# Doing the first part of a spectrum's element-wise work per four channels inside the forward transforms

**Profiler page.** One profiled execution on the slowest core, in us unless ns is written; L12 is line 12 of the kernel. 1 busy time (PEld: TensorE's weight loads), 2 busy tenths in 40 slices (PEclk: granted clock), 3 DMA queues, 4 the chain that ended last, 5 costly groups with the idle time before them and its releaser, 6 DMA issues.

```text
span 11317.7 us, 233717 instructions
## 1 busy us (share of the span) xinstructions
PE 9567.6 (85%) x92418; PEld 7549.3 (67%) x92418; DVE 7851.2 (69%) x11724; ACT 6874.6 (61%) x9665; POOL 3115.4 (28%) x1551
## 2 busy tenths in 40 slices
PE   5888888888888888888888888888888888888887
PEld 4666666666666666666666666666666666666666
DVE  5677676676766767767767677676676776767765
ACT  4556665566655666656666556665566655666555
POOL 1222232232222322223223223232232222322223
PEclk8999999999999999999999999999999999999998
DMA  2101111011111011110111101111011111011100
GB/s 43 37 20 25 37 38 37 22 23 37 38 36 28 16 37 38 37 35 15 33 37 38 36 22 24 36 38 36 23 23 37 38 37 29 15 37 38 37 22 22
DMA packets 1695783, 354.73 MB, mean 31 GB/s; under 512 B 1626000, under 2 KB 1629072, under 8 KB 1694608
## 3 DMA queue, kind: packets, MB, share of 16 engines
q1 hardware_dynamic: 1620880, 204.08, 10.5%
q10 hardware_dynamic: 73728, 134.25, 3.2%
HBM read 136.80 MB, written 134.22 MB: 24 GB/s over the span
## 4 chain that ended last, share of the span: by engine, by line
issue 34%; PE 26%; DVE 19%; POOL 10%; ACT 7%; SPq 2%; DMA 1%; ACTq 1%; DVEq 0%; POOLq 0%
POOL pr L1474 6%; PE large L731 5%; PE large L811 4%; PE large L575 3%; DVE mx L1284 3%; DVE qm L1311 2%; PE large L723 2%; PE large L659 2%; DVE bn L1183 2%; PE small L703 1%; PE large L663 1%; DVE g L1353 1%; PE large L586 1%; ACT ks L955 1%; DVE planes L1234 1%
## 5 line engine op out<-in xcount | busy, mean ns | idle before, releaser
L1474 POOL TENSOR_TENSOR pr<-pr 128x1024 bf16<-128x1024 f32 x1024 | 1997.5, 1951 | 6044.7 <-ACT pr L1020 6024.9
L731 PE MATMUL large<-qm,ks 128*128 128x256 f32 x8192 | 2374.6, 441 | 86.6 <-issue 79.0
L731 PEld LDWEIGHTS large<-qm,ks 128*128 128x128 f32 x8192 | 1758.2, 226 | 357.9 <-issue 101.6
L1020 ACT ACTIVATE pr<-large 128x1024 f32<-128x1024 f32 x1024 | 1048.9, 1024 | 1075.0 <-PE large L740 1061.1
L679 PE MATMUL large<-ks,qm 128*128 128x128 bf16 x8192 | 719.9, 254 | 956.2 <-ACT qm L967 598.6
L1284 DVE TENSOR_REDUCE mx<-large 128x16 f32<-128x1024 f32 x1024 | 1206.5, 1220 | 392.9 <-PE large L679 383.2
L679 PEld LDWEIGHTS large<-ks,qm 128*128 128x128 bf16 x8192 | 624.8, 114 | 988.2 <-issue 987.4
L1311 DVE TENSOR_SCALAR qm<-large,q_scale,q_bias 64x512 f32<-64x512 f32 x1024 | 779.1, 798 | 556.4 <-PE large L740 423.4
L575 PE MATMUL large<-qp,conv_w 128*128 128x512 bf16 x4608 | 1045.1, 381 | 14.7 <-DVE qp L1205 14.7
L703 PE MATMUL small<-vt,pr 128*128 128x34 bf16 x32768 | 986.3, 178 | 37.6 <-POOL pr L1474 37.1
L703 PEld LDWEIGHTS small<-vt,pr 128*128 128x128 bf16 x32768 | 934.1, 97 | 107.0 <-issue 49.3
(11 more groups left out here) (142 smaller groups left out, 18586.5 us busy)
## 6 DMA issues: line engine op xcount, KB each, us to landing
gfo<-x SPq DMA_DIRECT2D x512, 256.0 KB, 3.3
out<-planes ACTq DMA_DIRECT2D x512, 256.0 KB, 2.2
vt<-vs SPq DMA_DIRECT2D x2048, 32.0 KB, 2.9
qm<-pos_t SPq DMA_DIRECT2D x16, 64.0 KB
ks<-c_eye SPq DMA_DIRECT2D x16, 32.0 KB
xt<-L_conv_W SPq DMA_DIRECT2D x2, 144.0 KB
inv_h<-c_inv_h SPq DMA_DIRECT2D x1, 128.0 KB
w_p<-proj_t SPq DMA_DIRECT2D x8, 2.0 KB
```

What stands on the lines that cost most here:

```text
L731: nc.tensor.matmul(p[:, a * 256:(a + 1) * 256], ks[:, u % 2, 4 * s + a, :], qm[:, u % 2, 4 * s + a, :], start=a % 2 == 0, stop=False, skip ...
L1020: act(pr[:, s, :, :], slots.get("st", 2 * u + s)[:, :].rearrange("p (a n) -> p a n", a=4), ACT.Exp)\
L1474: eng.tensor_tensor(w.bitcast(bf16)[:, 0::2], w, w.bitcast(bf16)[:, 1::2], ALU.subtract)\
```

**Timings so far.**

| what | value |
|---|---|
| time, median of 3 runs | 11315.66 us (11305.72 to 11330.54) |
| the profiled execution: time, span | 11319.53 us, 11317.7 us |
| busy, share of the span: PE / DVE / ACT / POOL | 85% / 69% / 61% / 28% |
| granted TensorE clock, mean | 0.927 |
| chain that ended last: issue / PE / DVE / POOL / ACT | 34% / 26% / 19% / 10% / 7% |

**Reference program.**

```python
fre = jnp.fft.rfft2(xc, axes=(-2, -1), norm='backward')
amp = jnp.abs(fre)
pha = jnp.angle(fre)
amp_fea = amp * cw(amp_w) + cw(amp_b)
pha_fea = pha * cw(pha_w) + cw(pha_b)
real = amp_fea * jnp.cos(pha_fea) + 1e-08
imag = amp_fea * jnp.sin(pha_fea) + 1e-08
out = jax.lax.complex(real, imag) + 1e-08
out = jnp.abs(jnp.fft.irfft2(out, s=(h, w), axes=(-2, -1), norm='backward'))
```

**Change tried.** The first part, four channels at a time, as the transforms deliver them.

As soon as ACT has copied a group of four channels (128 x 260 values of each plane) out of the forward transform, ACT squares that group, POOL sums it, and DVE makes sizes, maximum, minimum, order and reciprocal of it. The units keep the reciprocals of the groups 2 and 3 (units 0 and 1; groups 6 and 7 of the second half in units 9 and 10) and, in unit 0, the rest of group 3. The operations on 1040 values go from units 0, 1 and 9, and the reciprocals from units 2, 3, 10 and 11.

```diff
+        def part(p, k):
+            return p[:, 4 * (k % 4) * KW:4 * (k % 4 + 1) * KW]
...
# ScalarE, in forward()
+                        if g >= 4 * hf + 2:
+                            squares(g - 2, img)
                         if nxt and g == 3:
                             queries(1, img)
...
+                        if g == 4 * hf + 4:
+                            squares(g - 1, img)
...
+                def squares(k, img):
+                    re, im, a, b, c, e = plane
+                    if k == 0:
+                        for done in out_done:
+                            eng.wait_ge(done.sem, done.before(img, 64))
+                    eng.wait_ge(act_z.sem, act_z.now(img, k + 1))
+                    act(part(a, k), part(re, k), ACT.Square)
+                    act(part(b, k), part(im, k), ACT.Square).then_inc(ew_act.sem, 1)
...
# ScalarE, in spectrum()
-                    if t == 0:
...
-                        eng.wait_ge(act_z.sem, act_z.now(i, 4 * hf + 4))
-                        act(a, re, ACT.Square)
-                        act(b, im, ACT.Square).then_inc(ew_act.sem, 1)
...
# VectorE
+                def ratio(k, img, step):
+                    re, im, a, b, c, e = (part(p, k) for p in plane)
+                    if step == "sizes":
+                        eng.wait_ge(act_z.sem, act_z.now(img, k + 1))
...
+                        size(c, re)
+                        known(size(e, im), img)
+                    if step == "order":
+                        eng.wait_ge(dve_ratio.sem, dve_ratio.now(img, dve_ratio.made))
+                        eng.wait_ge(ew_pool.sem, ew_pool.now(img, 7 * (k // 4) + k % 4 + 1))
+                        known(v.tensor_tensor(b, c, e, ALU.max), img)
+                        eng.wait_ge(dve_ratio.sem, dve_ratio.now(img, dve_ratio.made))
+                        v.tensor_tensor(c, c, e, ALU.min)
+                        known(v.tensor_scalar(b, b, TINY, None, ALU.max), img)
+                        eng.wait_ge(dve_ratio.sem, dve_ratio.now(img, dve_ratio.made))
+                        v.tensor_tensor(e, c, e, ALU.is_lt)
+                    if step == "inverse":
+                        known(v.reciprocal(b, b), img)
...
-                    if (t, part) == (0, 0):
...
-                        size(c, re)
-                        size(e, im).then_inc(ew_dve.sem, 1)
-                    if (t, part) == (1, 0):
...
-                        then(v.tensor_tensor(b, c, e, ALU.max))
-                        then(v.tensor_tensor(c, c, e, ALU.min))
-                    if (t, part) == (1, 1):
-                        then(v.tensor_scalar(b, b, TINY, None, ALU.max))
-                        then(v.tensor_tensor(e, c, e, ALU.is_lt))
-                    if t in (2, 3):
-
-                        k = 2 * (t - 2) + part
-                        quarter = slice(k * CH * KW // 4, (k + 1) * CH * KW // 4)
-                        last = v.reciprocal(b[:, quarter], b[:, quarter])
...
# VectorE, in the units
-                        if u == MIDDLE + 1:
-                            spectrum(1, 0, 0)
-                            spectrum(1, 1, 0)
+                        if u == 0:
+                            dve_ratio.made = 11
+                            ratio(2, i, "inverse")
+                        elif u == 1:
+                            ratio(3, i, "inverse")
+                        elif u in (MIDDLE + 1, MIDDLE + 2):
+                            ratio(u - 3, i, "inverse")
...
+                        if u == 0:
+                            ratio(3, i, "sizes")
+                            ratio(3, i, "order")
...
# VectorE, behind unit 8
-                            for g in range(4, 8):
-                                mirror(g, i)
+                            dve_ratio.made = 16
+                            mirror(4, i)
+                            mirror(5, i)
+                            ratio(4, i, "sizes")
+                            mirror(6, i)
+                            ratio(4, i, "order")
+                            mirror(7, i)
+                            ratio(4, i, "inverse")
+                            for k in range(5, 8):
+                                ratio(k, i, "sizes")
+                                ratio(k, i, "order")
+                                if k == 5:
+                                    ratio(k, i, "inverse")
...
# VectorE, forward transform of the next image's first half
                     mirror(2, n)
+                    dve_ratio.made = 0
+                    ratio(0, n, "sizes")
+                    ratio(0, n, "order")
                     row_max(0, n, 1)
                     queries(1, n, 1)
                     mirror(3, n)
                     value_rest(1, n, 1)
+                    ratio(1, n, "sizes")
+                    ratio(1, n, "order")
                     row_max(1, n, 1)
+                    ratio(0, n, "inverse")
+                    ratio(1, n, "inverse")
+                    ratio(2, n, "sizes")
+                    ratio(2, n, "order")
...
# GpSimd
+                def power(k, img):
+                    a, b = part(plane[2], k), part(plane[3], k)
+                    eng.wait_ge(ew_act.sem, ew_act.now(img, 7 * (k // 4) + k % 4 + 1))
+                    eng.tensor_tensor(a, a, b, ALU.add).then_inc(ew_pool.sem, 1)
...
+                        if u == MIDDLE:
+                            for k in range(4, 8):
+                                power(k, i)
...
+                if layer0:
+                    for k in range(4):
+                        power(k, n)
```

More of the change, by code:

```diff
@@ L160, in build @@
         act_cat = signal("act_cat", UNITS)
-        ew_dve = signal("ew_dve", 2 * 6)
-        ew_act = signal("ew_act", 2 * 4)
-        ew_pool = signal("ew_pool", 2 * 4)
+        dve_ratio = signal("dve_ratio", 2 * 16)
+        ew_dve = signal("ew_dve", 2 * 3)
+        ew_act = signal("ew_act", 2 * 7)
+        ew_pool = signal("ew_pool", 2 * 7)
         pe_i1 = signal("pe_i1", 4)
@@ L176, in build @@
         dve_step0 = signal("dve_step0", 27)
-        dve_step1 = signal("dve_step1", 60)
+        dve_step1 = signal("dve_step1", 52)
         pool_step = signal("pool_step", 8)
@@ L620, in inverse @@
                 def inverse(j):
-                    eng.wait_ge(ew_dve.sem, ew_dve.now(i, 6 * (j // 2) + 6))
+                    eng.wait_ge(ew_dve.sem, ew_dve.now(i, 3 * (j // 2) + 3))
                     eng.wait_ge(*slots.emptied(i, "i1", j))
@@ L987, in spectrum @@
                     re, im, a, b, c, e = plane
-                    if t == 0:
-                        if hf == 0:
-                            for done in out_done:
-                                eng.wait_ge(done.sem, done.before(i, 64))
-                        eng.wait_ge(act_z.sem, act_z.now(i, 4 * hf + 4))
-                        act(a, re, ACT.Square)
-                        act(b, im, ACT.Square).then_inc(ew_act.sem, 1)
                     if t == 1:
-                        eng.wait_ge(ew_pool.sem, ew_pool.now(i, 4 * hf + 1))
+                        eng.wait_ge(ew_pool.sem, ew_pool.now(i, 7 * hf + 4))
                         act(a, a, ACT.Sqrt).then_inc(ew_act.sem, 1)
                     if t == 3:
-                        eng.wait_ge(ew_pool.sem, ew_pool.now(i, 4 * hf + 2))
+                        eng.wait_ge(ew_pool.sem, ew_pool.now(i, 7 * hf + 5))
                         act(c, c, ACT.Arctan).then_inc(ew_act.sem, 1)
                     if t == 5:
-                        eng.wait_ge(ew_dve.sem, ew_dve.now(i, 6 * hf + 5))
+                        eng.wait_ge(ew_dve.sem, ew_dve.now(i, 3 * hf + 2))
                         act(e, c, ACT.Sin)
@@ L1026, in program @@
                             window(u + 2, i, 0)
-                            spectrum(u // 8, 0)
                         exponentials(u, 0)
@@ L1218, in conv @@
                             link(last)
-                def spectrum(hf, t, part):
-                    re, im, a, b, c, e = plane
-                    if (t, part) == (0, 0):
[L1225 to L1228, removed]
-                        size(c, re)
-                        size(e, im).then_inc(ew_dve.sem, 1)
-                    if (t, part) == (1, 0):
-                        eng.wait_ge(ew_dve.sem, ew_dve.now(i, 6 * hf + 1))
-                        eng.wait_ge(ew_pool.sem, ew_pool.now(i, 4 * hf + 1))
-                        then(v.tensor_tensor(b, c, e, ALU.max))
-                        then(v.tensor_tensor(c, c, e, ALU.min))
-                    if (t, part) == (1, 1):
-                        then(v.tensor_scalar(b, b, TINY, None, ALU.max))
-                        then(v.tensor_tensor(e, c, e, ALU.is_lt))
-                    if t in (2, 3):
-                        k = 2 * (t - 2) + part
-                        quarter = slice(k * CH * KW // 4, (k + 1) * CH * KW // 4)
-                        last = v.reciprocal(b[:, quarter], b[:, quarter])
[L1244 to L1247, removed]
```

(48 more changed lines are left out.)

**Effect.** The edit hardly moved the run time (-0.18%).

| what | before | after |
|---|---|---|
| time, median of 19 runs | 11315.66 us (11296.14 to 11339.58) | 11294.47 us (11285.91 to 11315.43) |
| profiled execution: time, span | 11319.53 us, 11317.7 us | 11315.43 us, 11313.6 us |
| busy, share of the span: PE / DVE / ACT / POOL | 85% / 69% / 61% / 28% | 84% / 70% / 61% / 28% |
| chain that ended last: PE / issue / DVE / ACT / POOL | 26% / 34% / 19% / 7% / 10% | 39% / 24% / 17% / 13% / 3% |

The ratio after to before is 0.9982, 95% interval [0.9975, 0.9989]: 0.18% faster, about 21 us, or 0.7 us per image of about 350 us. The forecast was 11010 us.

What follows compares the result with a forecast made beforehand. The prediction took VectorE to set the pace where the change acts, TensorE during the second transform. 4.5 + 4 + 1.5 - 0.5 = 9.5 us per image, times 32 about 305 us, gave 11010 us, range 10870 to 11200.

Steps and rivals of the forecast that it cites:

- VectorE sets the pace in units 1 to 3, so freeing 10 us of it gives 4 us per image: Units 1 to 3: VectorE, busy 18.52 of 20 us, is the limit; roughly 10 us freed, 4 us counted per image.
- With the sum and most of the work done during the transform TensorE no longer stands in unit 9, 4.5 us: Start of unit 9: TensorE's 2.85 us wait for queries and its slowed score product vanish, about 4.5 us per image.
- Behind the wait TensorE's group of eight runs in 1.9 us instead of 3.6 once the wait is gone: Unit 9, TensorE's next score product: 1.89 us instead of 3.60, giving 1.71 us per image.
- 1.5 us more in the second half beside unit 9: Units 9 to 11: roughly 8 us of VectorE become free, of which 1.5 us per image is counted.
- The transforms hide the small operations, charge 0.5 us: Forward transforms: the added small operations should fit into idle time; 0.5 us per image is charged.
- The way to the other side that was named: Transforms: in-order VectorE waits for ACT and GpSimd stretch them beyond the units' gain; about 11400 us, chance of slower 0.07.

**Why the prediction was wrong.**

The kernel became 0.18% faster (ratio 0.9982 [0.9975, 0.9989]) where 2.7% was forecast. (An image's pass has sixteen attention units, 0 to 15; the second forward transform lies in unit 8, the first one behind unit 15. Times of units are means over 30 images of a trace.) **The main cause: the change took VectorE's work out of units where TensorE waits for ScalarE, not for VectorE, and in unit 9, where TensorE does wait for VectorE, it left VectorE's queue slightly longer than it was (the queries start 12.63 us behind the transform, before 11.95).** With the second half's four reciprocals put back into units 10 and 11, three of which the change had put ahead of those queries, the kernel takes 0.9865 of the time before.

- **VectorE sets the pace in units 1 to 3, so freeing 10 us of it gives 4 us per image: failed.** The forecast took VectorE's 18.52 busy us of 20 for the pace, and ScalarE's 17.59 for the next limit; ScalarE was the first. After the change VectorE is busy for 12.61 of 20, and for 31.73 us instead of 41.24 in units 1 to 3: the 10 us were freed. Yet units 0 to 3 take 60.44 us instead of 60.19. With all but 8 of 1040 columns of the first half's maximum, minimum, order and reciprocals left out of the kernel before, and nothing added to the transforms, the ratio was 0.9998 [0.9988, 1.0007]. What ends TensorE's wait there is ScalarE: with its two query copies in units 0 to 3 of the changed kernel cut from 1.34 to 0.59 us (seven of eight pairs of windows left out), these units fell to 57.23 us and the kernel to 0.9867 of the time before. The page before had the row that tells it, by what ended the idle time before TensorE's score product:

```profile
L679 PE MATMUL large<-ks,qm 128*128 128x128 bf16 x8192 | 719.9, 254 | 956.2 <-ACT qm L967 598.6
```

  598.6 us of 956.2 end with ScalarE's copies, 18.7 us per image. In the view of that line VectorE ends 250.1 and 107.5 us; by the trace its first share lies in units 9, 10, 12 and 13 (unit 10 with 0.4 us per image), nearly all of its second in unit 4, and nothing of either in units 0 to 3:

```profile
  ACT qm L967: 598.6, 261
  DVE vs L1292: 250.1, 117
  DVE qm L1311: 107.5, 32
```

- **With the sum and most of the work done during the transform TensorE no longer stands in unit 9, 4.5 us: right on what waits and on its price, wrong on the step that the work would be done during the transform.** The maximum, the minimum and GpSimd's sum did leave the place they had. But the second transform lasts only some 11 us, its groups come ready one by one up to its end, and each costs VectorE about 4 us with its reciprocal (0.43 to 0.5 for the sizes, three times 0.43, 0.29 and 1.77). So VectorE was still busy with them when the transform was over, and the reciprocals of groups 4, 5 and 6, 5.3 us, now stood ahead of the queries, where before all four stood in units 10 and 11. The forecast counted nothing for that delay. The queries came 12.63 us behind the transform (before 11.95), TensorE waited 3.42 us (before 2.85), and units 8 and 9 together grew from 74.39 to 74.95 us. With the four reciprocals back in units 10 and 11 the queries came 7.56 us behind the transform, and unit 9 took 12.07 us instead of 17.23. These 5.16 us are the wait of 3.42 and the 1.69 by which the two groups of matmuls behind it ran faster (1.62 and 3.09 us against 1.08 and 1.94), within 0.05. Units 8 and 9 then take 69.77 us, 4.62 less than before the change: the forecast gain was there, and this placing spent it.

- **Behind the wait TensorE's group of eight runs in 1.9 us instead of 3.6 once the wait is gone: right, where the wait went.** It took 3.09 us in the changed kernel and 1.94 with the reciprocals put back. The granted clock accounts for it. Two windows of the changed kernel, one up to the end of its wait, one behind it, then one of the run with the reciprocals put back, in which TensorE did not stand (window, length, busy us of PE, its weight load, DVE, ACT and POOL, then the granted clock, DMA share and GB/s):

```profile
5598.00:5608.00 10.00, 7.20 (x69) 4.34 (x68) 9.62 (x15) 8.57 (x12) 3.26 (x2) 1.00 0.00 0
5608.60:5610.50 1.90, 1.88 (x17) 1.88 (x18) 1.87 (x3) 0.00 (x0) 0.00 (x0) 0.59 0.00 0
```

```profile
5545.00:5548.00 3.00, 3.00 (x38) 2.51 (x36) 2.89 (x7) 2.97 (x3) 0.00 (x0) 1.00 0.03 5
```

  The clock is 0.59 of 2.4 GHz behind the 3.42 us of standing, near the lower level of 1.2 GHz, and 1.00 without it.

- **1.5 us more in the second half beside unit 9: the direction was right, the size 0.87 in units 10 to 12.** They took 44.04 us instead of 44.91, and 44.44 with the reciprocals back.

- **The transforms hide the small operations, charge 0.5 us: TensorE did not slow in them, VectorE did not get through.** The stretch with the first transform took 112.60 us instead of 112.48. Unit 8 with the second became 0.99 us shorter, but that is no gain: before, ScalarE's two squares of 1.05 us stood between the transform and unit 9's first exponential, at which unit 9 begins here, and what left unit 8 came back in unit 9. No run had this part alone.

The sum that came about, by the traces: -0.99 (unit 8), +1.55 (unit 9), -0.87 (units 10 to 12), and little else, about -0.2 us per image in the two profiled executions, where -9.5 were forecast; the medians of 19 runs say -0.7. The way to the other side that was named, transforms stretched by in-order waits, did not come about.

**What to carry to other kernels.**

An engine that is busy for nine tenths of a stretch need not set its pace: look at what ended the idle time of the engine that must not stand, here TensorE's score product, unit by unit. Work moved ahead of a deadline helps only if the engine gets through it before the deadline: count what of it becomes ready how late, and keep whatever nobody waits for yet (here reciprocals that are read two units later) behind the operation that others wait for. And a change that comes out at nothing may hold a gain and a loss of the same place: one part put back made 0.9982 into 0.9865.

**What the runs showed of the hardware.**

Four steps of VectorE on the planes that ran beside one operation of GpSimd took 1.4 to 1.7 us longer, at 260 columns as at 1040. The comparison of 260 columns takes 0.43 us alone and took 2.05 beside GpSimd's 1.90 us (5602.93 to 5604.83); before, the maximum of 1040 columns took 2.85 us, against 1.24 at its shortest. This cost unit 9 about 3 us both before (1.61 + 1.69 on maximum and minimum) and after (1.41 on the sizes, 1.62 on the comparison), so cutting the operations into quarters did not lessen it. The Trainium skill, "SBUF — State Buffer", section "SBUF: two separate sides", says that a VectorE operation with two inputs in SBUF and a GpSimd operation that reads SBUF take turns at a shared port pair: whichever starts first has it for its whole instruction, and the other fully blocks. The trace agrees: the comparison started 0.13 us behind GpSimd's operation and ended 0.28 us behind its end. The reciprocals, which read one plane, were not stretched: all 256 of the changed kernel took 1.72 to 1.78 us, among them one that ran beside two of GpSimd's operations (5596.11).
